# Normalised rows moved from VectorE to ScalarE, with a per-row bias made on GpSimd

### Which function is being tuned?

```python
def _layernorm(x, axis=-1, eps=1e-05):
    m = jnp.mean(x, axis=axis, keepdims=True)
    v = jnp.var(x, axis=axis, keepdims=True)
    return (x - m) / jnp.sqrt(v + eps)

x = x + xattn0(_layernorm(x), ctx)
x = x + ffn0(_layernorm(x))
x = x + xattn1(_layernorm(x), ctx, mask)
x = x + ffn1(_layernorm(x))
```

### What was edited?

The four tiles of an LN event are written by ScalarE in place of VectorE, at the LN event's place in the order, as x * rstd + nmr, both one value per row. GpSimd makes nmr = -mean * rstd in two more 128x4 steps, so an LN follows four GpSimd steps in place of two. The counts of rstd_done go from 2 to 4 for each set of statistics.

```diff
@@ moves(e)
-        return {"step": 1} if e[2] < NT - 1 else {"step": 1, "stat": 1, "rstd": 2}
+        return {"step": 1} if e[2] < NT - 1 else {"step": 1, "stat": 1, "rstd": 4}
@@ buffers
+        nmr = sb("nmr", [P, 2, NT])
@@ GpSimd, LN_STATS
                         pool.tensor_scalar(rstd[:, b], mv[:, b, :, 1], LN_EPS, None, ALU.add).then_inc(rstd_done, 1)
-                        pool.wait_ge(rstd_done, cnt.value("rstd", at["rstd"] + 1))
+                        pool.tensor_scalar(nmr[:, b], mv[:, b, :, 0], -1.0, None, ALU.mult).then_inc(rstd_done, 1)
+                        pool.wait_ge(rstd_done, cnt.value("rstd", at["rstd"] + 2))
                         pool.tensor_tensor(rstd[:, b], rstd[:, b], half[:, :], ALU.pow).then_inc(rstd_done, 1)
+                        pool.wait_ge(rstd_done, cnt.value("rstd", at["rstd"] + 3))
+                        pool.tensor_tensor(nmr[:, b], nmr[:, b], rstd[:, b], ALU.mult).then_inc(rstd_done, 1)
@@ ScalarE
+                    elif op == "LN_STATS" and e[2] == NT - 1:
+                        made["rstd", e[1]] = at["rstd"] + 4
+                    elif op == "LN":
+                        b = e[1]
+                        act.wait_ge(rstd_done, cnt.value("rstd", made["rstd", b]))
+                        for i in range(NT):
+                            nc.scalar.activation(xn[:, b, i, :], x[:, b, i, :], ACT.Identity, bias=nmr[:, b, i:i + 1],
+                                                 scale=rstd[:, b, i:i + 1]).then_inc(xn_done, 1)
@@ VectorE
-                            made["rstd", b] = at["rstd"] + 2
-                    elif op == "LN":
-                        b = e[1]
-                        dve.wait_ge(rstd_done, cnt.value("rstd", made["rstd", b]))
-                        for i in range(NT):
-                            V.tensor_scalar(xn[:, b, i, :], x[:, b, i, :], mv[:, b, i, 0:1], rstd[:, b, i:i + 1],
-                                            ALU.subtract, ALU.mult).then_inc(xn_done, 1)
```

More of the change, by code:

```diff
@@ L754, in _ @@
             cnt = Counts(act, ("pj", "s", "t", "o", "y", "z", "gu", "yf", "xn", "kept", "qkv", "wol",
-                               "piece0", "piece1", "piece2"))
+                               "rstd", "piece0", "piece1", "piece2"))
             for m in range(2):
```

### What did one profiled run look like?

How to read it: one execution, slowest core, us unless ns; L and a number is a source line. 1 busy time by engine, 2 the same in 40 slices (tenths; PEclk the granted TensorE clock), 3 DMA queues, 4 the chain that set the end, 5 groups by cost and what they waited for, 6 DMA issues and landing times.

```text
span 1692.7 us, 25591 instructions
## 1 busy us (share of the span) xinstructions
PE 1630.7 (96%) x7784; PEld 1334.9 (79%) x7784; DVE 1020.5 (60%) x2174; ACT 734.9 (43%) x1443; POOL 593.9 (35%) x546
## 2 busy tenths in 40 slices
PE   5999999999999899999979999999999998999998
PEld 4777888888888778888757788888888886788886
DVE  6876666666666655436378766666666666644543
ACT  4335555555555342332242455555555553323321
POOL 1434323332332353543314233233323332544532
PEclk9999999999999999999989999999999999999999
DMA  4001001100000210210130001010100011202201
GB/s 146 1 20 32 29 4 31 31 13 19 31 12 1 88 52 24 74 59 4 57 104 1 19 32 32 0 31 31 31 0 31 12 38 51 75 2 73 62 1 50
DMA packets 35151, 59.43 MB, mean 35 GB/s; under 512 B 2432, under 2 KB 19584, under 8 KB 35072
## 3 DMA queue, kind: packets, MB, share of 16 engines
q1 hardware_dynamic: 34000, 55.32, 10.2%
q0 software_dynamic: 544, 2.10, 0.4%
q10 hardware_dynamic: 528, 1.05, 0.2%
HBM read 54.26 MB, written 4.19 MB: 35 GB/s over the span
## 4 chain that ended last, share of the span: by engine, by line
PE 58%; issue 23%; POOL 11%; DVE 5%; ACT 2%; DMA 0%; POOLq 0%; DVEq 0%; ACTq 0%
PE bank L566 39%; PE bank L694 10%; PE bank L584 8%; POOL area L527 5%; POOL area L532 5%; PE bank L731 1%; DVE area L858 1%; ACT area L788 1%; DVE xn L911 1%; DVE prob L959 1%; POOL x L516 1%; ACT area L824 1%; POOL rstd L505 0%; DMA prob<-in_ctx 0%; DVE bn L898 0%
## 5 line engine op out<-in xcount | busy, mean ns | idle before, releaser
L566 PE MATMUL bank<-area 128*128 128x512 f32 x1968 | 539.3, 409 | 6.5 <-DVE area L942 2.4
L566 PE MATMUL bank<-xt,area 128*128 128x512 f32 x2304 | 537.5, 390 | 5.2 <-DVE xt L858 5.2
L566 PEld LDWEIGHTS bank<-xt,area 128*128 128x128 f32 x2304 | 431.7, 188 | 95.9 <-issue 6.4
L566 PEld LDWEIGHTS bank<-area 128*128 128x128 f32 x1968 | 350.4, 191 | 69.7 <-issue 7.3
L858 DVE TENSOR_TENSOR area<-bank,area 128x512 fp32r<-128x512 f32 x416 | 282.5, 688 | 182.9 <-ACT area L788 177.7
L522 POOL TENSOR_SCALAR prob<-prob,srec,any_valid 128x512 f32<-128x512 f32 x272 | 208.5, 772 | 516.0 <-DVE srec L965 514.7
L772 ACT ACTIVATE prob<-prob,smin 128x512 f32<-128x512 f32 x272 | 196.6, 723 | 211.9 <-DVE smin L959 211.9
L527 POOL TENSOR_TENSOR area<-raw,area 128x512 fp32r<-128x512 f32 (+2 forms) x144 | 221.0, 1551 | 165.7 <-ACT area L824 165.4
L788 ACT ACTIVATE area<-bank 128x512 fp32r<-128x512 f32 x320 | 186.7, 588 | 116.0 <-PE bank L584 115.9
L694 PE MATMUL bank<-area 128*128 128x512 f32 x768 | 219.3, 395 | 3.2 <-DVE area L858 3.2
L983 DVE TENSOR_TENSOR prob<-bank,xn 128x512 f32<-128x512 f32 x64 | 44.3, 692 | 259.8 <-ACT xn L828 257.3
(11 more groups left out here) (73 smaller groups left out, 1100.7 us busy)
## 6 DMA issues: line engine op xcount, KB each, us to landing
raw<-in_L_ffn_w_gate_up SPq DMA_DIRECT2D x32, 512.0 KB, 3.4
raw<-in_L_xattn_Wq SPq DMA_DIRECT2D x16, 512.0 KB, 3.9
raw<-in_L_xattn_Wo SPq DMA_DIRECT2D x16, 512.0 KB, 3.6
raw<-in_L_ffn_w_down SPq DMA_DIRECT2D x16, 512.0 KB, 3.8
x<-in_x SPq DMA_DIRECT2D x4, 1024.0 KB, 9.0
out<-x SPq DMA_DIRECT2D x8, 512.0 KB, 3.0
prob<-in_ctx POOLq DMA_DIRECT2D x2, 1024.0 KB, 7.0
raw<-in_L_xattn_Wk SPq DMA_DIRECT2D x16, 128.0 KB, 2.2
```

Of the source, the lines that this page charges most:

```text
L566: last = nc.tensor.matmul(dst, w, m, start=i == 0, stop=i == len(ops) - 1)
```

### What were the times without the change?

| | |
|---|---|
| time, median of 3 runs | 1692.86 us (1691.94 to 1695.71) |
| the profiled execution | 1694.44 us, span 1692.7 us |
| PE busy | 1630.7 us (96%) |
| DVE busy | 1020.5 us (60%) |
| ACT busy | 734.9 us (43%) |
| POOL busy | 593.9 us (35%) |
| DVE L911 (the LN tiles) | x64, 528 / 543 / 2559 ns least / median / most |
| PE L584 waits for DVE L911 | 16.3 us in 4 waits, the longest 4.7 us |
| POOL L503 (add eps), 128x4 | x16, mean 232 ns |
| POOL L505 (pow), 128x4 | x16, mean 1040 ns |
| busy in 30:60 us | PE 25.38, DVE 26.82, ACT 14.04 us |

### What was expected?

TensorE, 96% busy, was taken as the bound, so LNs count only near it. Per pair, +7.4 us of delays less 2.7 and 1 us before the feed-forward layer give +3.7, +7 us in two: 1700 us, range 1688 to 1708.

### Did it help?

Run time went up by 1.8%.

| | before | after |
|---|---|---|
| time, median | 1693.88 us (1691.94 to 1695.71, 4 runs) | 1723.82 us (1722.88 to 1725.03, 4 runs) |
| ratio, 95% interval | | 1.0177 (1.016 to 1.0195) |
| span of the profiled execution | 1692.7 us | 1720.9 us |
| PE busy, 7784 matmuls | 1630.7 us | 1638.5 us |
| ACT busy | 734.9 us | 780.0 us |

The account below looks back on a forecast made before the run.

Parts of the forecast that it names:

- 3.7 us for a pair: Net per pair: losses of +7.4 us against -2.7 and -1 us before the feed-forward layer; +7 us in two pairs.
- tiles taken as too fast: Every LN: ScalarE needs about 2.5 us for four tiles, from copies with a bias at 0.62 us; VectorE about 1.92.
- LNs taken as having slack: All LNs: xn comes about 1.1 us later, but an LN matters only where TensorE stands near it.
- a gap at Q: At 108 us: ScalarE's copy of Q behind LN(1) moves from 108.77 to about 111.4 us; TensorE stands +1.9 us.
- six places in a pair: First LN(0) +1.5, LN(1) +2, LNs near 82 and 95 us +1 each, Q +1.9, before feed-forward -2.7 and -1 us.
- the first layer's two: First LN(0): K0, Q0 and transposed tiles' copies run behind it, +1.5 us; LN(1) ahead of ternary sum, +2 us.
- The two near 82 and 95 us: LNs near 82 and 95 us have their transposes right behind them: +1 us each.
- 2 us for the LN ahead of it: LN(1) ahead of ScalarE's sum over the ternary weights, for which TensorE already waits 1.96 us: +2 us more.
- The gain: LN before feed-forward: off VectorE's tiles stretched beside GpSimd's split, ScalarE's end near 568.1 us: -2.7 us, and -1 us.
- further 1 us: Before the feed-forward layer: -1 us for a shorter slow stretch after the gap.
- The other side: VectorE's relief in 30:60 us removes early delays; up to -4.9 us per pair stays, 1683 us; chance of faster 0.2.

### Why was the prediction wrong?

The measured time is 1723.8 us, 29.9 us (1.77%) slower; the forecast was slower too, but by only 7 us, 1700 us with a range to 1708. The sign and most of the places of gain and loss were seen, the size was not.

**Main cause.** Fourteen of the 16 normalisations (LNs) end later, and TensorE stands close behind nearly all of them. The two GpSimd steps start the tiles 0.6 us later in most of them, and the four tiles take 2.93 us on ScalarE against 1.92 on VectorE. So six of the eight LNs in a pair are complete 1.4 to 1.9 us later after their statistics, the first 0.9 us later, and only the one ahead of the feed-forward layer sooner. With the steps alone, tiles still on VectorE, the kernel took 1704.7 us, +10.5 us; with the steps left out of the changed kernel, and a column of zeros as the bias, it took 14.2 us less than with them. Second, one LN of each pair stands on ScalarE ahead of its copy of Q: with that LN put behind the copy the kernel took 1714.65 us, 10.2 us less (each time against the kernel before beside it). Against that stand 5.0 us of gain. The rest, 29.9 - 10.5 - 10.2 + 5.0 = 14.2 us, is what remains for the slower tiles and for what else stands behind them. It is a difference, not a run of its own, and the parts overlap. Of the whole, 7.8 us are TensorE's own work done more slowly, at a mean granted clock of 0.984, not 0.989: its busy time rose from 1630.7 to 1638.5 us over the same 7784 matmuls.

Two simpler accounts do not hold alone. If only the ScalarE blocked by its tiles counted, tiles nearly as late but written by VectorE should have cost 10 to 15 us, and they cost 27.7. That kernel is not a clean measure of lateness, though: its tiles also hold up VectorE's own copies, and it lacks the gain ahead of the feed-forward layer (TensorE waits 6.20 us there, not 2.25). If only lateness counted, a later LN at Q should have gained nothing, and it gained 10.2.

**The steps that failed.** The forecast summed 3.7 us for a pair, and the first pair grew by 14.55. Of the 10.9 us between them 2.0 lie in the first layer, 1.5 at the LNs near 82 and 95 us, 2.7 at Q, 0.9 at an LN that was put at nothing, 2.1 between the two LNs of the feed-forward layer and 1.7 from there to the end of the pair. They come from three steps: tiles taken as too fast, LNs taken as having slack, and a gap at Q priced without the clock behind it.

**How long a tile takes.** The forecast took 0.62 us for each tile from ScalarE's copies with one per-row operand, the two of them 1.24 us. The tiles have two such operands; one takes 799 ns (median), and four 2.93 us, not 2.5. The copies of 128x512 from SBUF with no such operand take 626 ns in the same trace. The Trainium skill, "ScalarE: Activation LUTs", section "What ACT_TABLE_LOAD costs", gives 186 ns + 0.833 ns for each element of a row, 93 ns for each pointer operand, and 93 ns of overlap between neighbours. An estimate from it is 799 ns for a tile and 2.9 us for four; the trace agrees to within 0.03 us.

**Which LNs count.** The forecast found six places in a pair: two in the first layer, those near 82, 95 and 108 us, and the one before the feed-forward layer. It took the first layer's two at 3.5 us and they cost 5.46 (0.84 + 3.43 + 1.19). The two near 82 and 95 us were taken at 1 us each and cost 1.53 and 1.97. Left out were the LN(0) at 66 us, after which the copies of the ternary weights' transposes stand (0.88 us), and the LN(1) inside the feed-forward layer: its transposes began at once before, and now wait 1.76 us. A transpose that shows no wait in the profile before was read as one with slack. It had almost none: VectorE's tiles ended less than 0.2 us ahead of the transposes' start at 84.18 and 96.92 us. With the two GpSimd steps alone, 0.6 us of lateness, six stretches of the first pair grew by 0.50 to 0.77 us each, and the two waits for xn in the feed-forward layer by 0.55 and 0.49 us: all eight LNs reach TensorE.

**What a gap does to the clock.** The forecast took 1.9 us for the copy of Q. TensorE's wait there grew by 2.21 us, from 1.05 to 3.26, and behind it the granted clock was 0.57 for 7 us, where before it was 1.00: the stretch grew by 4.64 us in all. Part of that wait is the LN's own lateness (with the steps alone it was 1.65 us). With the LN put behind the copy of Q the wait is 0.22 us, the clock 1.00. The forecast credited the clock only where the change shortens a gap, not where it makes one. The Trainium skill, "TensorE: Matmul & The Clock Gate", section "What's actually happening", gives the two levels as 1.2 and 2.4 GHz. Three 128x512 products take 1.64 us in the low stretch and 0.95 in the high one, a step in that direction, of somewhat less than a factor of two.

**The order at the sum over the ternary weights.** The forecast charged 2 us for the LN ahead of it. The wait did grow, from 1.96 to 4.83 us. But with that LN put behind the sum as well the kernel gained only 0.9 us more, less than the intervals resolve: TensorE then stands for the tiles of the same LN (its waits for xn rise from 24.8 to 29.4 us in all while those for the sum fall from 9.6 to 3.9). Sum and tiles are both wanted next and both are on ScalarE, so the price is in having moved the tiles there, not in the order.

**The gain.** At the LN before the feed-forward layer the wait went as forecast: four tiles take 2.93 us beside GpSimd's split, not 5.75, TensorE waits 2.25 us, not 4.71, and the stretch up to it shrank by 2.70 us, as the forecast had it. With this LN alone on ScalarE the kernel took 5.0 us less than with the steps alone. The forecast's further 1 us, for a shorter slow stretch behind a shorter gap, has no such cause shown: TensorE did come through the products behind this LN 0.75 us sooner (6.72 us from 582.85 to 589.57, before 7.47 from 570.91 to 578.38), but with the steps alone, where the gap is longer than before, 0.94 us sooner. So that part of the forecast was luck. And later in the layer came a slow part that the kernel before has not (0.83 in 10 us against 1.00; 1.7 us in the stretch to the end of the first pair, 1.9 with the steps alone). What sets that one off stayed open. The Trainium skill, "SBUF — State Buffer", section "SBUF: two separate sides", states that VectorE and GpSimd exclude each other on a shared port, for VectorE operations in a two-port mode or with two inputs in SBUF, and that ScalarE never waits there. All three traces agree: the two-operand tiles take 5.75 us, the form with two SBUF inputs 6.89 us beside the same split, ScalarE's 2.93.

**The other side.** That the relief of VectorE would take back the early delays (1683 us) did not happen. VectorE's busy time in the first 60 us fell from 41.90 to 32.17 us, but TensorE's fell with it, 40.43 to 35.48 us, and it did 147 matmuls there, not 176: it waited on what ScalarE and GpSimd now did later. The 4.9 us in a pair on which the 1683 us rest follow from no row that it names; its own gain was 3.7.

### What carries over to other kernels?

Where a reduction, small steps, a wide pass and a transpose form one chain, count its whole latency and charge every occurrence whose consumer starts within that lateness of its end, not only those that show a wait today. Take a tile's time from a row with the same number of per-row operands. When work moves to another in-order engine, look at the next copy behind it in that engine's list: the LN of each pair put behind one copy was worth 10.2 us. Moving just the LN that collides with GpSimd keeps the 5.0 us gain, but the kernel that did so still had the two added steps in every LN and took 1699.7 us, 5.5 us more than the kernel before; with the steps for that LN alone nothing was run.

### What did the runs show of the hardware that was not expected?

- Four GpSimd steps on 128x4 are not free: 0.24, 0.23, 1.04 and 0.20 us, and the two added start the tiles 0.4 to 0.6 us later in each of the 16 LNs; with them alone the kernel took 10.5 us more.
- The form with a second SBUF input, a broadcast column, is stretched beside GpSimd as much as the two-operand form: 6.89 us for four tiles of about 0.75 us, which take 2.74 us elsewhere.
- The collision works the other way too. With the tiles gone from VectorE, its mask pass moved up beside the first GpSimd step, which took 0.56 us in place of 0.23. The tiles of this LN start 2.30 us after that step began, elsewhere 1.98, and this LN cost more than its neighbour (1.97 us, not 1.53):

```profile
101.33 0.69 DVE L898 TENSOR_SCALAR mask_add<-mask_u 128x1024 f32<-128x1024 uint8 x1
101.56 0.56 POOL L504 TENSOR_SCALAR rstd<-mv 128x4 f32<-128x4 f32 x1 [4.40 <-DVE mv L916]
```

- A wait of TensorE of 3.26 us was followed by 7 us at a granted clock of 0.57, and one of 2.47 us at the same place, with the tiles nearly as late on VectorE, by 4 us at 0.57; waits of 0.22 and 1.65 us there, in the kernels with the LN behind Q and with the steps alone, by a clock of 1.00. The wait alone does not decide it: in the feed-forward layer the same wait of 2.22 us is followed by 1.00 in the kernel before and by 0.83 in 10 us after the change.
